# Fewer kinds of work on GpSimd in the small graph's sums, another way to fetch single answers, and an iota behind the eight-head gathers

**Trace summary.** One profiled execution on the slowest core, in us unless ns is written; L12 is line 12 of the kernel. 1 busy time (PEld: TensorE's weight loads), 2 busy tenths in 40 slices (PEclk: granted clock), 3 DMA queues, 4 the chain that ended last, 5 costly groups with the idle time before them and its releaser, 6 DMA issues. The chain is left out here.

```text
span 6114.4 us, 66166 instructions
## 1 busy us (share of the span) xinstructions
PE 4095.0 (67%) x17366; PEld 2942.8 (48%) x17366; DVE 3270.5 (53%) x7012; ACT 2791.0 (46%) x6229; POOL 3088.9 (51%) x3135
## 2 busy tenths in 40 slices
PE   7888555558837777356495776857776774555665
PEld 4555344447724455222264445846565762323465
DVE  7444355566555666699634665255556125445532
ACT  4777333323335566466343442335553213666532
POOL 3666566634545666277414552436663323666333
PEclk8999766668967777699796887967776886777888
DMA  4444533356643333355503223543333324666356
GB/s 133 149 150 151 116 91 92 93 120 192 172 111 88 96 98 96 73 167 166 140 1 61 47 44 108 180 117 96 96 96 77 111 63 131 182 186 184 80 161 201
DMA packets 442552, 720.99 MB, mean 118 GB/s; under 512 B 150695, under 2 KB 322521, under 8 KB 437660
## 3 DMA queue, kind: packets, MB, share of 16 engines
q1 hardware_dynamic: 299057, 374.14, 22.0%
q0 software_dynamic: 139600, 337.72, 20.5%
q10 hardware_dynamic: 3530, 4.89, 0.2%
HBM read 565.71 MB, written 153.73 MB: 118 GB/s over the span
## 5 line engine op out<-in xcount | busy, mean ns | idle before, releaser
L631 PE MATMUL ps<-msg,same 128*125 128x256 f32 (+1 forms) x2496 | 959.2, 532 | 598.9 <-issue 281.9
L631 PEld LDWEIGHTS ps<-msg,same 128*125 128x125 f32 x2496 | 589.7, 257 | 894.4 <-issue 591.8
L888 POOL DMA_INDIRECT msg<-d_gat,src_i x416 | 406.4, 977 | 264.7 <-PE ps L949 133.4
L253 POOL DMA_INDIRECT rec<-rec,slot_i x391 | 379.8, 971 | 293.6 <-DVE rec L431 123.6
L607 POOL DMA_INDIRECT msg<-d_lin,src_i x416 | 393.2, 945 | 265.0 <-issue 109.0
L607 POOL DMA_INDIRECT msg<-rel_rows,src_rel x416 | 399.5, 960 | 212.3 <-issue 101.4
L607 POOL DMA_INDIRECT msg<-d_gat,src_i x416 | 394.0, 947 | 217.1 <-issue 93.3
L949 PE MATMUL ps<-msg,same 128*125 128x260 f32 x832 | 304.1, 505 | 164.9 <-DVE agg_c L1111 136.8
L278 PE MATMUL ps_f<-w,hs 128*128 128x256 f32 x1568 | 382.7, 397 | 36.0 <-DVE rec L431 19.0
L2741 PE MATMUL ps_y<-pr,ident 128*128 128x447 f32 (+1 forms) x448 | 210.2, 596 | 237.9 <-DVE pr L2823 237.9
L278 PEld LDWEIGHTS ps_f<-w,hs 128*128 128x128 f32 x1568 | 299.6, 197 | 145.1 <-issue 61.9
(11 more groups left out here) (633 smaller groups left out, 10018.2 us busy)
## 6 DMA issues: line engine op xcount, KB each, us to landing
w<-in_L_ffn_packed SPq DMA_DIRECT2D x170, 514.0 KB
fil<-rec SPq DMA_DIRECT2D x104, 512.0 KB
rows<-bc_d SPq DMA_DIRECT2D x96, 447.0 KB
rel_rows<-row SPq DMA_DIRECT2D x25, 896.0 KB
got<-answered SPq DMA_DIRECT2D x30, 560.0 KB
ahead<-in_L_ffn_packed SPq DMA_DIRECT2D x8, 2052.0 KB
lo_rows<-ffn_lo_r SPq DMA_DIRECT2D x32, 500.0 KB
msg<-d_gat,src_i POOLq DMA_INDIRECT x832
```

The source lines that it names most:

```text
L253: nc.gpsimd.indirect_dma_start(k.rec, bass.IndirectOffsetOnAxis(slot_i[0:some_rows, c:c + 1], 0), rec[0:some_rows, g % R, j, :], None).the ...
L631: nc.tensor.matmul(ps[:, j, 0:width], same[:, g % 2, j, :], msg[:, g % R, j, 0:width], start=True, stop=True).then_inc(mm, 1)
L888: nc.gpsimd.indirect_dma_start(msg[:, g % R, j, :], None, table, bass.IndirectOffsetOnAxis(idx[:, n:n + 1], 0)).then_inc(msg_in[g % R], 16)
```

**Old kernel.**

| what | value |
|---|---|
| time, median of 3 runs | 6114.22 us (6108.22 to 6116.4) |
| profiled execution, its own time | 6116.17 us |
| its span | 6114.4 us |
| PE busy | 4095.0 us (67%) |
| DVE busy | 3270.5 us (53%) |
| POOL busy | 3088.9 us (51%) |
| ACT busy | 2791.0 us (46%) |
| small graph's gathers, first and last start | 3271.0 and 3669.7 us |
| single answers' gathers, first and last start | 5010.9 and 5050.7 us |

**Reference program.**

```python
# layer 1 experts: a small attention graph of 32768 edges (and a loop per node) scores the 4 experts
h = (x_flat @ W_gat).reshape(M, HEADS, NUM_EXPERTS)
e = leaky_relu(a_src[src] + a_dst[dst], 0.2)
ee = exp(e - e_max[dst]); alpha = ee / (denom[dst] + 1e-16)
agg = segment_sum(h[src] * alpha[:, :, None], dst, num_segments=M)
# layer 2 graph: the same with eight heads over 50000 edges; sums of 256 numbers a node
out = segment_sum(attn[:, :, None] * Wh[:, src], dst, num_segments=N)
# layer 2 experts: one expert a token, at most C tokens an expert
y_tok = ybuf[idx, pos_g] * (prb * kept)[:, None]
y = nan_to_num(y, nan=0.0, posinf=10000.0, neginf=-10000.0)
x = x + y
# layer 3 graph: the cosine cutoff, prepared while layer 2's answers are fetched
C = 0.5 * (cos(edge_weight * (pi / CUTOFF)) + 1.0)
```

**Modification.**

- The eight-head sums end with an iota of one column on GpSimd, and GpSimd waits for it.
- The small graph's sums take both index lists from loads made in the `head` stage ahead, use ramps that the kernel keeps anyway instead of three iotas, clear `zero` on VectorE, and load `own` behind four `lo_rows` loads.
- `fetch_rows` has a buffer for each of the 25 gathers; ScalarE weighs each tile; the replacement takes five operations of VectorE for six; GpSimd adds the first three groups to `x`.

```diff
+            at_hand, settled = s.sb("at_hand", [128, 1]), s.sem("settled")
...
+                if att:
+                    nc.gpsimd.iota(at_hand[:], [[0, 1]], base=0, channel_multiplier=1, allow_small_or_imprecise_dtypes=True).then_inc(settled, 1)
+                    pool.wait_ge(settled, 1)
...
-    RING, STEP = 10, 5
+    RING, STEP = NT, 5
+    LATER = 3
...
-            mask, const = s.sb("mask", [P, 3, STEP * D], mybir.dt.uint8), s.sb("const", [P, 3])
+            mask, none = s.sb("mask", [P, 2, STEP * D], mybir.dt.uint8), s.sb("none", [P, 1])
+            bound, tidy, weighed = s.sb("bound", [P, STEP * D]), s.sem("tidy"), s.sem("weighed")
...
+                if clean:
+                    for g in range(LATER):
+                        pool.wait_ge(tidy, g + 1)
+                        nc.gpsimd.tensor_tensor(k.x[:, span(g), :], k.x[:, span(g), :], rows[:, span(g), :], ALU.add)
...
             @block.scalar
             def _(act):
+                if clean:
+                    for t in range(NT):
+                        act.wait_ge(got_in[t], 16)
+                        nc.scalar.activation(rows[:, t, :], got[:, t, :], ACT.Copy, scale=wt[:, 0, t:t + 1]).then_inc(weighed, 1)
                 if extra is not None:
                     act.wait_ge(red, 1)
                     nc.scalar.activation(cut[:], turn_q[:], ACT.Sin, scale=math.pi / 20).then_inc(sines, 1)
...
                 def cleaned(g):
+                    dve.wait_ge(weighed, (g + 1) * STEP)
                     v = rows[:, span(g), :].rearrange("p t f -> p (t f)")
-                    c.step(nc.vector.tensor_tensor(mask[:, 0, :], v, v, ALU.not_equal))
-                    c.step(nc.vector.tensor_scalar(mask[:, 1, :], v, BIG, None, ALU.is_gt))
-                    c.link(nc.vector.tensor_scalar(mask[:, 2, :], v, -BIG, None, ALU.is_lt))
-                    for q in range(3):
-                        c.link(nc.vector.copy_predicated(v, mask[:, q, :], const[:, q:q + 1].to_broadcast([P, STEP * D])))
-                    c.step(nc.vector.tensor_tensor(k.x[:, span(g), :], k.x[:, span(g), :], rows[:, span(g), :], ALU.add))
+                    c.step(nc.vector.tensor_scalar(mask[:, 0, :], v, 0.0, 0.0, ALU.mult, ALU.not_equal))
+                    c.step(nc.vector.tensor_scalar(bound[:], v, 1.0e4, -1.0e4, ALU.min, ALU.max))
+                    c.link(nc.vector.tensor_tensor(mask[:, 1, :], v, v, ALU.not_equal))
+                    c.link(nc.vector.copy_predicated(v, mask[:, 0, :], bound[:]))
+                    nc.vector.copy_predicated(v, mask[:, 1, :], none[:].to_broadcast([P, STEP * D])).then_inc(tidy, 1)
+                    dve.wait_ge(tidy, g + 1)
+                    if g >= LATER:
+                        c.step(nc.vector.tensor_tensor(k.x[:, span(g), :], k.x[:, span(g), :], rows[:, span(g), :], ALU.add))
 
...
                 if clean:
-                    c.step(nc.vector.memset(const[:, 0:1], 0.0))
-                    c.step(nc.vector.memset(const[:, 1:2], 1.0e4))
-                    c.link(nc.vector.memset(const[:, 2:3], -1.0e4))
+                    c.link(nc.vector.memset(none[:], 0.0))
                 if extra is not None:
                     c.link(nc.vector.tensor_scalar(turns_i[:], k.edge_w[:], 1.0 / 20, None, ALU.mult))
...
                 for g in range(GROUPS + 2):
                     if g < GROUPS:
-                        weigh(g)
+                        if not clean:
+                            weigh(g)
...
-def small_edge_sums(k, table, tgt, top, agg, src_c, dst_c, also=()):
+def small_edge_sums(k, table, tgt, top, agg, idx, dsti, also=()):
...
-                sp.dma_start(idx[:], src_c).then_inc(loaded, 16)
-                sp.dma_start(dsti[:], dst_c).then_inc(loaded, 16)
-                sp.dma_start(own[:], table.rearrange("(t p) f -> p t f", p=P)).then_inc(loaded, 16)
                 for g in range(LG):
+                    if g == 4:
+                        sp.dma_start(own[:], table.rearrange("(t p) f -> p t f", p=P)).then_inc(own_in, 16)
...
-                nc.gpsimd.iota(r125[:], [[1, P]], base=0, channel_multiplier=0, allow_small_or_imprecise_dtypes=True).then_inc(made, 1)
-                nc.gpsimd.iota(r25[:], [[1, NT]], base=0, channel_multiplier=0, allow_small_or_imprecise_dtypes=True).then_inc(made, 1)
-                nc.gpsimd.iota(minus_p[:], [[0, 1]], base=0, channel_multiplier=-1, allow_small_or_imprecise_dtypes=True).then_inc(made, 1)
-                nc.gpsimd.memset(zero[:], 0.0).then_inc(made, 1)
-                pool.wait_ge(loaded, 48)
...
-                act.wait_ge(made, 4)
+                nc.scalar.activation(minus_p[:], k.ramp_p[:], ACT.Copy, scale=-1.0).then_inc(turned_sign, 1)
+                act.wait_ge(turned_sign, 1)
...
-                dve.wait_ge(loaded, 48)
+                nc.vector.memset(zero[:], 0.0).then_inc(zeroed, 1)
...
-                                 rows_d=k.tokens.rearrange("(t p) f -> p t f", p=P))
+                                 rows_d=k.tokens.rearrange("(t p) f -> p t f", p=P), lists=[(ffn_src[:], a["ffn_src_c"]), (ffn_dst[:], a["ffn_dst_c"])])
```

More of the change, by code:

```diff
@@ L1624, in fetch_rows @@
     nc = k.nc
-    RING, STEP = 10, 5
+    RING, STEP = NT, 5
+    LATER = 3
     GROUPS = NT // STEP
-    BIG = 3.4028234e38
     with stage(k) as s:
@@ L1685, in weigh @@
                             n = (g * chosen + q) * STEP + t % STEP
-                            into = rows[:, t, :] if norm or clean else k.x[:, t, :]
+                            into = rows[:, t, :] if norm else k.x[:, t, :]
                             dve.wait_ge(got_in[n % RING], 16 * (n // RING + 1))
@@ L1689, in weigh @@
                                 dve.wait_ge(used, g * STEP * chosen + t % STEP + 1)
[L1690 to L1694, removed]
+                            nc.vector.scalar_tensor_tensor(into, got[:, n % RING, :], wt[:, q, t:t + 1], into, ALU.mult, ALU.add).then_inc(used, 1)
                     dve.wait_ge(used, (g + 1) * STEP * chosen)
@@ L2855, in small_edge_sums @@
     with stage(k) as s:
-        idx, dsti = s.sb("idx", [Q, GT], I32), s.sb("dsti", [Q, GT], I32)
         dstf, tile_of, lo, minus_lo = (s.sb(n, [Q, GT]) for n in ("dstf", "tile_of", "lo", "minus_lo"))
-        r125, r25, minus_p = s.sb("r125", [Q, P]), s.sb("r25", [Q, NT]), s.sb("minus_p", [Q, 1])
+        minus_p = s.sb("minus_p", [Q, 1])
         msg = s.sb("msg", [Q, R, J, W])
@@ L2869, in small_edge_sums @@
         ps_s, ps_q, weighed, ps = s.ps("ps_s", [Q, 2, 2, 512]), s.ps("ps_q", [Q, 512]), s.ps("weighed", [Q, 2, 512]), s.ps("ps", [P, 512])
-        loaded, made, chain, known, topped = (s.sem(n) for n in ("loaded", "made", "chain", "known", "topped"))
+        own_in, zeroed, turned_sign, chain, known, topped = (s.sem(n) for n in ("own_in", "zeroed", "turned_sign", "chain", "known", "topped"))
         far_done, pick_done, off_done, lo_done, exp_done = (s.sem(n) for n in ("far", "pick", "off", "lo", "exp"))
@@ L2918, in sums @@
                         nc.tensor.matmul(ps[:, 0:NT * W], oh_lo[:, g % 2, j, :], spread[:, g % 2, j, :], start=False, stop=False).then_inc(mm, 1)
-                pe.wait_ge(made, 4)
+                pe.wait_ge(zeroed, 1)
                 nc.tensor.matmul(ps[:, 0:NT * W], zero[:, 0:P], zero[:], start=True, stop=False)
@@ L2947, in places @@
                         n = g * J + j
-                        ins = nc.scalar.activation(off[:, j, :], r125[:], ACT.Abs, bias=minus_lo[:, n:n + 1])
+                        ins = nc.scalar.activation(off[:, j, :], k.ramp_r1[:], ACT.Abs, bias=minus_lo[:, n:n + 1])
                     ins.then_inc(off_done, 1)
@@ L2984, in weights @@
                     nc.vector.tensor_tensor(oh_hi[:, g % 3, :, :], tile_of[:, g * J:(g + 1) * J].unsqueeze(2).to_broadcast([Q, J, NT]),
-                                            r25[:].unsqueeze(1).to_broadcast([Q, J, NT]), ALU.is_equal).then_inc(hi_done, 1)
+                                            k.ramp_t[:].unsqueeze(1).to_broadcast([Q, J, NT]), ALU.is_equal).then_inc(hi_done, 1)
                     dve.wait_ge(sc_mm, g + 1)
@@ L3011, in spreads @@
                                                 rows_of(g)[:, j, :].unsqueeze(1).to_broadcast([Q, NT, W]), ALU.mult).then_inc(ready, 1)
-                dve.wait_ge(loaded, 48)
+                nc.vector.memset(zero[:], 0.0).then_inc(zeroed, 1)
                 c.link(nc.vector.tensor_copy(dstf[:], dsti[:]))
                 split_index(nc, c, dstf[:], tile_of[:], lo[:], dsti[:])
-                nc.vector.tensor_scalar(minus_lo[:], lo[:], -1.0, None, ALU.mult).then_inc(known, 1)
+                nc.vector.tensor_scalar(minus_lo[:], lo[:], -1.0, -1.0, ALU.mult, ALU.add).then_inc(known, 1)
                 dve.wait_ge(topped, 1)
                 c.link(nc.vector.tensor_copy(topq[:], ps_q[:, 0:H]))
-                dve.wait_ge(made, 4)
                 for g in range(LG + 1):
@@ L3026, in _ @@
                 mine = tgt[:].rearrange("p h t -> p t h")
```

(6 more changed lines are left out.)

**Effect.** Run time stayed within half a per cent, up by 0.35%.

The kernel became slower. It takes 6131.72 us (median of 9 runs, 6124.48 to 6145.85), and the kernel before, taken beside it, 6111.11 us (median of 9, 6103.78 to 6118.92). The ratio is 1.0035, 95% interval 1.0025 to 1.0046. The forecast was 6118 us and a range of 6104 to 6130.

What follows compares the result with a forecast made beforehand. Stages closed by barriers add; the fetch of single answers is the largest term, with VectorE held behind ScalarE's sine. +15 (fetch) - 8 (small sums) - 3 (behind the eight-head sums) gives +4 us: 6118 us, range 6104 to 6130.

Steps and rivals of the forecast that it cites:

- The main cause of the slowdown: Fetch of single answers: VectorE waits for ScalarE's sine behind 25 products, so no group starts before the last gather has landed.
- The gathers' pace: Fetch of single answers: a gather takes 1.20 us plus 0.30 us of issue; the last one starts at 5047.5.
- the five operations of a group: Fetch of single answers: comparison 1.5 us, two operations of some 0.75 us, two masked copies of 1.6 us; 6.2 us in all.
- five groups are 31 us: Fetch of single answers: VectorE's five groups at 6.2 us each take 31 us, its two remaining additions 3 us.
- +15 us: Fetch of single answers: the stage ends near 5090, 15 us later than before.
- Brought up behind the gathers, it saves 3 us: Stage behind the eight-head sums: an earlier iota removes VectorE's 3.06 us wait for GpSimd's first sum, saving 3 us.
- The small sums' term: Small sums: gathers start some 8 us earlier, the list comes 5 to 8 us earlier, steady pace unchanged; about 8 us saved.
- The iota that moved to the scores' stage: Scores' stage: the late iota moves here, where its ramp is used 9 us in.

**Why the prediction was wrong.**

Its outline held, two of its terms did not, and the time came out 1.7 us above its range. The change costs 12 us by the two profiled spans and 21 and 14 us by two comparisons of many runs (14 us by the touched stages), where +4 us was forecast.

- **The main cause of the slowdown was foreseen.** In the fetch of single answers ScalarE's sine stands behind its 25 products in program order, and VectorE waits for that sine before it cleans its first group. VectorE stood idle for 41.95 us, and the stage grew from 66.1 to 88.1 us. With the sine moved ahead of the products, and nothing else altered, the stage took 58.6 us (7.5 us less than before the change) and the kernel was 0.3% faster than before instead of 0.35% slower. The gathers' pace and the five operations of a group (6.3 us, forecast 6.2) were as forecast, and the first group started 44.9 us into the stage, 1 us sooner than forecast.
- **The step that failed: "five groups are 31 us".** The forecast gave each of five groups five operations of VectorE and added the two additions left to VectorE. It priced each operation as if GpSimd were idle, and took GpSimd's three additions to `x` for work off the path. Beside an addition of GpSimd (3.51 us) VectorE's bounding operation took 3.50 us and not 0.82 us, three times, so 8.0 us were left out of the sum: +15 us were forecast for the stage and +22.0 measured (the start 1 us sooner than forecast is the difference). With those additions given back to VectorE, and nothing else altered, each bounding operation took 0.82 us, and the stage 84.3 us, less than with the help. By the Trainium skill (SBUF — State Buffer, section "SBUF: two separate sides") GpSimd and VectorE share one pair of ports, which a GpSimd operation or a VectorE operation in a mode with two ports holds for its whole length while the other waits. The trace agrees as to the wait, as the bounding operation ended 0.7 us behind GpSimd's addition; in which mode it ran, no row says.
- **The second step that failed: "Brought up behind the gathers, it saves 3 us".** This was the term for the stage behind the eight-head sums, in which VectorE scales each tile's sums and GpSimd adds them to `x`. The iota behind the eight-head gathers did bring that stage's own iota up by 7 us, and GpSimd's first sum by 3.4 us, and VectorE's wait of 3.06 us for it was gone. But GpSimd's sums now ran beside VectorE's first 15 multiplications, which took 10.49 us for 5.12 us before. Before, only the next five met a sum (4.51 us, now 1.75 us). So 5.4 us of holding up took the place of 3.1 us of waiting and 2.8 us of holding up: the stage went from 58.6 to 58.3 us, and the 3 us did not come.
- **The small sums' term was right, in this pair of traces.** Without their iotas and with the broadcast list's load at the front, the stage's first gather came 0.7 us in for 8.8, its first list 7.0 us in for 14.3, and the stage went from 448.2 to 440.2 us (-8.0, forecast -8), with 439.5 us behind the first gather in both. That rest is not so steady in other traces: the kernels with this part took 437.3 to 445.1 us for the stage and the two with the old one 448.0 and 448.2 us, so the gain is 3 to 11 us, by which traces one compares. With the change's other parts alone (the old fetch kept) the kernel was 10 us faster than before.
- **The iota that moved to the scores' stage** was there 7.3 us into it, 1.7 us before its ramp is used, as forecast. That stage is 0.4 us longer all the same. VectorE's last operation starts 12.7 us into it in both traces, so the 0.4 us come behind that, before the next stage opens; why, no run takes apart.
- **The sum, mended:** +22.0 for the fetch, -8.0 for the small sums, -0.3 and +0.4 for the two others, or +14 us. A second comparison of the same two kernels measured a ratio of 1.0023 (1.0011 to 1.0035), that is 14 us; the first one's 1.0035 (1.0025 to 1.0046) is 21 us. The two failed terms are 7.0 and 2.7 us of the 10 us between the forecast and the stages' sum. What the 7 us between the two comparisons are is open: the stages that the change doesn't touch varied by some 10 us in sum between two executions of the changed kernel. The range of 6104 to 6130 was also too narrow for that.

**What to carry to other kernels.**

When work is moved to another engine, read that engine's whole program in order: an operation that others wait for, left behind a loop, turns a pipelined stage into two in a row. And before small additions go to GpSimd, look at what VectorE does at that time: 3.5 us of GpSimd's work cost VectorE 2.7 us of waiting here, against the 1.4 us that the addition takes on VectorE itself. An engine that starts earlier is worth nothing if it then stands in the way of the one that the stage waits for.

**What the runs showed of the hardware that was not expected.**

- Which operations of VectorE are held beside GpSimd's additions: the one-input operation on 1280 numbers (0.82 us alone, 3.50 beside), and the addition of two tensors (1.49 us alone, 2.35 beside the first of three additions). The second of these took GpSimd 4.12 us for 3.51 us in the changed kernel, so the holding up goes both ways. The masked copy of a constant was not: 1.64 us while GpSimd was adding, 1.63 us while it was idle.
- The gathers of the single answers took GpSimd 1.21 us each with VectorE idle (none of 25 over 1.3 us), and 1.32 us each before the change, with VectorE cleaning at the same time (up to 1.74 us).
- The first iota of GpSimd behind a reduction over partitions comes 7.0 to 7.6 us late, whatever number of gathers lies between. Before the change it came at 3269.81 in a stage that opened at 3262.25, with no gather between, and at 4679.91 in one that opened at 4672.8, with 416; after it at 3706.8 in one that opened at 3699.8, with 256. The gathers themselves start 0.7 us into a stage. The Trainium skill (GPSIMD Engine Reference, section "Instruction dispatch") gives about 6 us for the first call of freshly loaded code of GpSimd; the delays here are 7.0 to 7.6 us, and that they are such a load no run here shows. An iota placed behind the gathers took that delay out of the next stage.
- ScalarE's product of a 125x256 tile took 0.51 us, VectorE's 0.35 us. Here the gathers' pace of 1.5 us hid both.
